# Mamba block with a path-choosing feed-forward: two weight preparations of GpSimd made at step 14 instead of step 46

### What is the reference?

```python
# state-space layer, residual and layer norm left out
x, z = split(h @ in_proj_w.T)
x = silu(conv1d(x, conv_w) + conv_b)
dt, B, C = split(x @ x_proj_w.T, [64, 80])
dt = softplus(dt @ dt_proj_w.T + dt_proj_b)
def step(hstate, inp):                         # over 1024 tokens
    hstate = exp(dt_t[..., None] * A) * hstate + (dt_t * u_t)[..., None] * B_t[:, None, :]
    y = einsum('bdn,bn->bd', hstate, C_t)
out = (y + x * D) * silu(z) @ out_proj_w.T + residual
# feed-forward layer
x_mixed = mix_kernel[0] * x[t-1] + mix_kernel[1] * x[t] + mix_kernel[2] * x[t+1]
h = einsum('bsd,pdm->bspm', x_mixed, W1) + b1          # 9 paths of 32
stacked_paths = einsum('bspm,pmd->bspd', h, W2) + b2
idx = argmax(tanh(x_mixed @ Wo1 + bo1) @ Wo2 + bo2)    # one path for each token
collapsed = stacked_paths[idx]
return layernorm(x + collapsed, gamma, beta)
```

### Which lines change?

The path selection and the mixed weights are made at q = 14 instead of 46, and the three weight products, each a `tensor_scalar` of 320 columns, become one `tensor_tensor` of 960 columns with both operands broadcast (the weights over the three mix factors, the mix factors over the 320 columns).

```diff
-MIXW = 46
+MIXW = 14
...
                 if q == MIXW:
                     pool.wait_ge(tail_loaded, 16)
                     nc.gpsimd.tensor_copy(pathsel[:, :, :], pathsel32.rearrange("p (k n) -> p k n", k=3)
                                           ).then_inc(pathsel_ready, 1)
-                    for i in range(3):
-                        last = ts(w1m[:, i, :], w1, mix[:, i:i + 1], None, ALU.mult)
-                    last.then_inc(w1m_ready, 1)
+                    tt(w1m[:, :, :], w1.unsqueeze(1).broadcast_to([P, 3, w1m.shape[2]]),
+                       mix.unsqueeze(2).broadcast_to([P, 3, w1m.shape[2]]), ALU.mult).then_inc(w1m_ready, 1)
```

### What did one profiled run look like?

One profiled execution on the slowest core, in us unless ns is written; L12 is line 12 of the kernel. 1 busy time (PEld: TensorE's weight loads), 2 busy tenths in 40 slices (PEclk: granted clock), 3 DMA queues, 4 the chain that ended last, 5 costly groups with the idle time before them and its releaser, 6 DMA issues. The chain is left out here.

```text
span 183.4 us, 2669 instructions; the slowest of 8 cores (179.8 to 183.4 us)
## 1 busy us (share of the span) xinstructions
PE 139.3 (76%) x774; PEld 85.8 (47%) x774; DVE 141.5 (77%) x255; ACT 130.1 (71%) x315; POOL 128.9 (70%) x107
## 2 busy tenths in 40 slices
PE   6899966689554699659696666997697968779760
PEld 2335944366252157345354423672453655448640
DVE  5196799992989979599988737999998499663443
ACT  3436799697997477996779698367978086935942
POOL 0309334898599999999999999999989467400000
PEclk9999999678858558975879585699758796966785
DMA  4700648279948791073990002273000000000000
GB/s 44 232 1 26 154 79 231 100 166 205 236 98 220 174 240 36 7 166 111 216 219 14 0 3 85 64 149 68 0 0 4 0 3 28 0 5 18 25 29 14
DMA packets 10000, 15.91 MB, mean 87 GB/s; under 512 B 2561, under 2 KB 7297, under 8 KB 9986
## 3 DMA queue, kind: packets, MB, share of 16 engines
q1 hardware_dynamic: 9986, 15.75, 36.4%
HBM read 13.15 MB, written 2.59 MB: 86 GB/s over the span
## 5 line engine op out<-in xcount | busy, mean ns | idle before, releaser
L1265 DVE TENSOR_TENSOR_SCAN st<-dec,st 128x996 f32<-128x996 f32 (+2 forms) x40 | 73.9, 1860 | 9.8 <-ACT dec L908 9.1
L1093 POOL TENSOR_TENSOR yc<-st,bc_rep 128x992 f32<-128x992 f32 (+2 forms) x39 | 69.8, 1797 | 11.6 <-DVE st L1265 11.6
L908 ACT ACTIVATE dec<-dt_rep,head 128x248 f32<-128x248 f32 (+2 forms) x156 | 58.8, 420 | 9.8 <-DVE st L1265 9.7
L1072 POOL TENSOR_TENSOR st<-du_rep,bc_rep 128x992 f32<-128x992 f32 (+2 forms) x18 | 35.5, 1970 | 0.0
L602 PE MATMUL by_bank<-yc,mid 128*32 128x248 f32 (+2 forms) x320 | 26.1, 408 | 5.3 <-POOL yc L1093 5.2
L1248 DVE TENSOR_TENSOR st<-du_rep,by_bank 128x992 f32<-128x992 f32 (+2 forms) x18 | 18.1, 1005 | 3.5 <-DMA du_rep<-du_rows 3.5
L508 PE MATMUL bank<-ht,wcx 128*128 128x248 f32 (+1 forms) x64 | 15.7, 407 | 0.0
L602 PEld LDWEIGHTS by_bank<-yc,mid 128*32 128x32 f32 x320 | 7.4, 118 | 17.6 <-POOL yc L1093 10.1
L917 ACT ACTIVATE rs<-mv,eps 128x2 f32<-128x2 f32 (+2 forms) x14 | 4.1, 291 | 14.5 <-DVE mv L1286 8.9
L508 PEld LDWEIGHTS bank<-ht,wcx 128*128 128x128 f32 x64 | 12.9, 224 | 3.0 <-issue 1.4
L647 PE MATMUL bank<-xm,tail 128*128 128x256 f32 (+3 forms) x18 | 8.3, 584 | 3.3 <-ACT u L831 2.7
(11 more groups left out here) (184 smaller groups left out, 251.6 us busy)
## 6 DMA issues: line engine op xcount, KB each, us to landing
dt_rep<-dt_rows SPq DMA_DIRECT2D x24, 124.0 KB, 3.4
du_rep<-du_rows SPq DMA_DIRECT2D x24, 124.0 KB, 3.8
bc_rep<-bc_rows SPq DMA_DIRECT2D x12, 186.0 KB, 4.3
tail<-in_tail SPq DMA_DIRECT2D x1, 800.0 KB, 6.4
dt_rows<-dtv SPq DMA_DIRECT2D x6, 124.0 KB, 1.8
du_rows<-duv SPq DMA_DIRECT2D x6, 124.0 KB, 1.8
bc_rep<-bc_rows SPq DMA_DIRECT2D x4, 156.0 KB, 2.9
dt_rep<-dt_rows SPq DMA_DIRECT2D x8, 62.0 KB, 2.3
```

The lines of the kernel that those rows point to most:

```text
L908: last = activate(cols[:, j, 1:], times[:, j, :], ACT.Exp, scale=a_cols[:, J * k + j, n:n + 1])
L1072: tt(segments(s)[:, :, 1:], replicas(du_rep, c)[:, :, k, :], bc_of(c)[:, 0, n, :].unsqueeze(1).broadcast_to([P, J, CH[c]]), ALU.mult).then ...
L1093: tt(products_of(s), segments(s)[:, :, 1:], bc_of(c)[:, 1, n, :].unsqueeze(1).broadcast_to([P, J, CH[c]]), ALU.mult).then_inc(cmul_done, 1)
L1265: nc.vector.tensor_tensor_scan(states, dec[s % 2][:, 0:size], states, 0.0, ALU.mult, ALU.add).then_inc(scan_done, 1)
```

### How fast was the old version?

| | before |
|---|---|
| time, median of 3 (lowest to highest) | 185.3 us (184.47 to 185.48) |
| the profiled execution: its time, its span | 185.22 us, 183.4 us |
| spans of the 8 cores | 179.8 to 183.4 us |
| granted TensorE clock, mean of a core | 0.79 to 0.82 of full speed |
| TensorE busy | 139.3 us (76%) |
| VectorE busy | 141.5 us (77%) |
| ScalarE busy | 130.1 us (71%) |
| GpSimd busy | 128.9 us (70%) |

### Faster or slower?

The edit cost 0.62% of the run time.

| | before | changed |
|---|---|---|
| time, median of 6 | 185.39 us | 186.25 us |
| ratio, with its 95% interval | | 1.0062 (1.0041 to 1.0084) |
| the profiled execution: its time, its span | 185.22 us, 183.4 us | 186.78 us, 184.7 us |
| spans of the 8 cores | 179.8 to 183.4 us | 181.1 to 184.7 us |
| GpSimd busy in the slowest core | 128.9 us | 127.6 us |

The account below looks back on a forecast made before the run. The prediction took GpSimd as off the chain around 102.5 us, with VectorE almost without a gap from 113.75 us. Nothing added and 0 to 0.4 us removed gave 185.0 us, range 183.9 to 186.1.

Parts of the forecast that it names:

- the work at step 14: At about 43.6 us, 0.52 us plus an estimated 2.1 us would fit GpSimd's 2.90 us idle gap, 0.3 us to spare.
- the way to slower: Broadcast operation no faster than the three replaced: gap overflows about 1 us, backlog lasts to scan at 96.24, 186.2 us; slower 0.15.
- nothing gained: Around 102.5 us GpSimd holds nobody up; its freed 3.76 us go into waiting for scans, at most 0.4 us left.
- an engine that is not on the chain: GpSimd, by its copy at 123.64 us: at most 0.4 us of the freed 3.76 us is left by then.
- 0 to 0.4 us removed: Gain on the path from taking 3.76 us off GpSimd at 102.52 us, limited by its waits for scans.
- one copy near 123 us: GpSimd's copy at 123.64 us follows a scan ending at 123.24, so at most 0.4 us of the freed time remains.
- nothing added: The 2.6 us of new work at step 14 fits GpSimd's idle gap and adds nothing to the path.

Follow-up runs that it names:

- the filler: The changed kernel plus one GpSimd product of 128x496 at q = 58, about 127 us, into a tile nothing reads; 1.0009 of the kernel before.

### Why was the prediction wrong?

**The cause.** The kernel became 0.62% slower (1.0041 to 1.0084), some 1.15 us, for two reasons. About 0.85 us lie in the slowest core and come from TensorE's clock. Freed of 3.76 us at 102.5 us, GpSimd hands over its products sooner, and on part of the cores TensorE's work at 130 to 137 us starts 0.7 us earlier. On four of the eight cores the granted clock then stays at 0.50 far into the next output projection; on core 2 up to 146 us, where it rose at 139 us before. The projection's matmuls take 3.41 us instead of 1.98 (core 2). The stage around them, from scan 32 to scan 34 of the 40 scans (counted from 0), takes 9.6 to 9.7 us on these cores; before, core 2 took 6.64 us and no core over 8.12 us. The metric takes the slowest of the eight cores, and that one took 8.07 us in this stage before, so the metric loses less than core 2 does. An operation of 1.02 us that does nothing but delay GpSimd at 127 us brought the time back to 1.0009 (0.9983 to 1.0036) of the kernel before, though not in every execution: in three of nine the slowest core still spanned 184.0 to 184.3 us. About 0.3 us come with the new form of the weight product and lie outside the cores' spans.

What goes with the long stage is where the fall of the clock meets the work. Of 64 cores in eight profiles, of both kernels and of five variants, the ten at 9.6 to 9.7 us are exactly those on which the clock had fallen 8.29 to 8.71 us ahead of scan 32. On core 2 the change turned 9.44 us into 8.56 us.

**Right: the work at step 14 is free.** The prediction put 2.6 us into an idle gap of 2.90 us, between the fifth and sixth product with C by its words; the time that it gives, 43.6 us, lies between the sixth and the seventh. The two operations took 0.52 + 1.80 us, and 0.58 us stayed idle in the slowest core; from scan 8 to scan 16 no core took over 28.0 us in either kernel. With nothing at step 14 and the weights made at the end, the kernel was as slow as changed, 1.0072 (1.0054 to 1.0089). So the way to slower that the prediction named, a gap that overflows, is not what happened; it needs the three old operations, which did fill the gap when they were moved alone (29.2 to 29.9 us from scan 8 to scan 16 on three cores). That this way gave 186.2 us, close to the 186.25 us measured, is chance.

**Right for cores that run like the one it read: nothing gained.** The prediction read the slowest core of the kernel before, which takes 8.07 us from scan 32 to scan 34, and where TensorE's waits for GpSimd vanish in other waits. Three cores of the changed kernel run like that, with 13.3 us from scan 28 to 32 and 8.07 to 8.08 us behind it, as that core had before. One of them, core 4, spans 181.1 us in both kernels. The core that it read, core 5, is itself one of the four slow ones in the changed kernel's execution.

**Wrong: "an engine that is not on the chain", and 0 to 0.4 us removed.** The prediction let GpSimd's freed time end in waits for scans, without effect on TensorE. On other cores GpSimd was on the path. In core 2 of the kernel before, TensorE waited 0.69 us for a product at 130.54 us, and VectorE 0.73 us for the scores behind it; with the change scan 32 came 0.70 us sooner. The prediction took GpSimd's lead from one copy near 123 us on one core. A view of all eight cores would have shown this wait.

**Wrong: the sum had no term for the clock.** It was "nothing added, 0 to 0.4 us removed", so an earlier start on TensorE was worth 0 or more. On core 2 the 0.70 us were given back and 2.33 us more (scan 34 at 147.37 instead of 145.04 us), because the matmuls of the next stage ran at 1.2 instead of 2.4 GHz. The page of the kernel before showed the clock changing all along the span (its granted clock in 40 slices, in tenths), so a term for it, of either sign, belonged in the range:

```profile
PEclk9999999678858558975879585699758796966785
```

**Wrong: all of the cost was looked for inside the span.** The time exceeds the slowest core's span by 1.79 us before and by 2.12 us changed. The form alone, at its old place, gave 2.12 us, and the three old operations at the new place 1.80 us: this part comes with the single `tensor_tensor`, not with the place. What spends the 0.3 us was not found.

**What stays open.** Why a clock that falls 8.29 to 8.71 us ahead of scan 32 stays down, and one that falls a little earlier or later rises in time. Two cores with nearly the same timeline lie on either side: on core 2 of the changed kernel the clock fell 8.56 us ahead and the stage took 9.68 us, on core 6 it fell 8.78 us ahead and the stage took 6.81 us. The Trainium skill, "TensorE: Matmul & The Clock Gate", Part 1, says that the same kernel can meet the clock's changes at different points from run to run; these two cores of one execution differ in the same way, by 0.22 us in the fall. That TensorE's own timing decides, and nothing else that the filler shifts, was inferred from the clock's records and not tried by matmuls added to TensorE alone. Open is also why the filler left three of nine executions slow.

### What carries over to other kernels?

Work taken off an engine moves others forward, and on TensorE an earlier start can meet a lower clock: read the granted clock of the stages behind a change, core by core, and allow for a stage at half speed in the range. The metric is the slowest of eight cores, so a loss on one core in four is a loss of the kernel, and the trace of one core can miss it. Compare also the time with the slowest span; a difference there is not to be found in any timeline.

### What did the runs show of the hardware?

- The granted clock stayed at 0.50 from 129 to 146 us in core 2 of the changed kernel, although TensorE was recorded busy for 9.95 of the first 10 us of it.
- Two tenths of a microsecond between a fall of the clock and the work went with nearly 3 us: with the fall 8.56 us ahead of scan 32 the next stage took 9.68 us, with 8.78 us it took 6.81 us, in one execution.
- On GpSimd one `tensor_tensor` of 960 columns with two broadcast operands took 1.80 us, where three `tensor_scalar` of 320 columns took 3.24 us.
- That one operation lengthens the time outside the span by 0.3 us, wherever it stands: 2.04 to 2.12 us (medians) in five kernels that have it, 1.79 to 1.82 us with the three old ones.
